# A fused decoder on one core: the next group's preparation and the previous group's feed-forward placed between the scan steps of a state space attention, and the mask of a cross attention carried as a 65th contraction row

**Trace summary.** One profiled execution on the slowest core, in us unless ns is written; L12 is line 12 of the kernel. 1 busy time (PEld: TensorE's weight loads), 2 busy tenths in 40 slices (PEclk: granted clock), 3 DMA queues, 4 the chain that ended last, 5 costly groups with the idle time before them and its releaser, 6 DMA issues. The chain is left out here.

```text
span 9587.4 us, 174050 instructions
## 1 busy us (share of the span) xinstructions
PE 7370.5 (77%) x67520; PEld 4504.5 (47%) x67520; DVE 5391.9 (56%) x9461; ACT 3617.1 (38%) x5636; POOL 1646.3 (17%) x1861
## 2 busy tenths in 40 slices
PE   2236668888885399998995899984777499988997
PEld 1015436666553266665554566651333145544554
DVE  6733376666663477774222777754665454545444
ACT  0022334444444166665222466662111143442221
POOL 0000000000002322221000322221332211212332
PEclk6556767777796599999996899996888797889998
DMA  0010010000015444442001444430000165640000
GB/s 8 0 33 16 15 23 17 18 17 17 18 24 150 138 109 108 106 102 79 0 0 44 104 104 107 109 74 9 0 0 0 32 130 108 131 93 5 4 9 7
DMA packets 594061, 495.47 MB, mean 52 GB/s; under 512 B 262410, under 2 KB 487618, under 8 KB 591682
## 3 DMA queue, kind: packets, MB, share of 16 engines
q1 hardware_dynamic: 584518, 482.14, 20.9%
q10 hardware_dynamic: 8928, 4.68, 0.2%
HBM read 420.87 MB, written 65.32 MB: 51 GB/s over the span
## 5 line engine op out<-in xcount | busy, mean ns | idle before, releaser
L2722 DVE TENSOR_REDUCE L_xattn_mx<-L_xattn_pm 128x1 f32<-128x386 f32 (+2 forms) x4000 | 2068.3, 569 | 821.7 <-PE L_xattn_pm L2582 451.9
L2690 ACT ACTIVATE L_xattn_E<-L_xattn_sc 128x800 f32<-128x800 f32 (+2 forms) x1664 | 1329.6, 837 | 939.4 <-PE L_xattn_sc L2627 748.3
L2582 PE MATMUL L_xattn_pm<-L_xattn_k,L_xattn_qb 128*128 128x386 bf16 (+2 forms) x4000 | 1239.2, 352 | 247.1 <-POOL L_xattn_qb L2521 148.7
L2627 PE MATMUL L_xattn_sc<-L_xattn_QS,L_xattn_KS 128*128 128x200 bf16 (+4 forms) x9728 | 1081.1, 242 | 46.6 <-ACT L_xattn_E L2690 45.9
L2612 PE MATMUL L_xattn_po<-L_xattn_E,L_xattn_v 128*9 128x100 f32 (+4 forms) x32768 | 925.0, 254 | 0.4 <-ACT L_xattn_E L2690 0.3
L2627 PEld LDWEIGHTS L_xattn_sc<-L_xattn_QS,L_xattn_KS 128*128 128x128 bf16 (+2 forms) x9728 | 695.3, 101 | 428.5 <-issue 227.9
L2612 PEld LDWEIGHTS L_xattn_po<-L_xattn_E,L_xattn_v 128*9 128x9 f32 (+4 forms) x32768 | 668.2, 93 | 210.4 <-issue 133.5
L2582 PEld LDWEIGHTS L_xattn_pm<-L_xattn_k,L_xattn_qb 128*128 128x128 bf16 (+1 forms) x4000 | 378.6, 99 | 644.4 <-DVE L_xattn_mx L2722 308.2
L2690 ACT ACTIVATE L_xattn_E<-L_xattn_sc,L_xattn_biasT 128x800 f32<-128x800 f32 (+1 forms) x384 | 355.2, 927 | 497.5 <-PE L_xattn_sc L2627 497.3
L2531 POOL COPY L_xattn_v<-L_xattn_kv 128x1408 f32<-128x1408 f32 x96 | 130.5, 1359 | 1997.8 <-PE L_xattn_po L2612 1957.5
L1341 POOL TENSOR_TENSOR l3a_hc<-l3a_hs,l3a_prm 128x400 f32<-128x400 f32 x256 | 268.8, 1051 | 615.1 <-DVE l3a_hs L1383 615.1
(11 more groups left out here) (606 smaller groups left out, 13049.4 us busy)
## 6 DMA issues: line engine op xcount, KB each, us to landing
L_xattn_KS<-kparts SPq DMA_DIRECT2D x576, 361.0 KB
L_xattn_kv<-in_ctx_dram SPq DMA_DIRECT2D x96, 704.0 KB
kparts<-skeys_part SPq DMA_DIRECT2D x32, 1083.0 KB
L_xattn_k<-kparts SPq DMA_DIRECT2D x96, 361.0 KB
skeys_kc<-in_ctx_dram SPq DMA_DIRECT2D x32, 704.0 KB
L_xattn_QS<-L_xattn_qparts SPq DMA_DIRECT2D x768, 12.5 KB
L_xattn_KS<-L_xattn_ownparts SPq DMA_DIRECT2D x384, 25.0 KB
l1a_kdram<-l1a_kd SPq DMA_DIRECT2D x64, 117.2 KB
```

The source lines that it names most:

```text
L2582: ins = nc.tensor.matmul(pm[bank][0:r, 0:width], qb16[p][:, w * 128:w * 128 + r], k16[p][:, cols], start=True, stop=own)
L2627: ins = nc.tensor.matmul(sc[n % 2][0:r, at:at + GC], KS[p][:, g, first[j]:first[j] + r], QSw[p][:, g * GC:(g + 1) * GC], start=True, stop= ...
L2690: nc.scalar.activation(E[n % NE][0:r, :].rearrange("s (e w) -> s e w", e=2), src, ACT.Exp, bias=0.0 if own else biasT[0:r, j, bass.ds(b, 1 ...
L2722: nc.vector.reduce_max(mx[p][0:r, w, c:c + 1], pm[bank][0:r, 0:min(KW, KEYS - c * KW)], AX).then_inc(z["emptied"], 1)
```

**Starting point.**

| | before |
|---|---|
| time, median of 3 | 9531.57 us (9505.56 to 9579.81) |
| profiled execution | 9589.12 us, span 9587.4 us |
| mean granted TensorE clock | 0.833 |
| busy: TensorE matmul / VectorE / ScalarE / GpSimd | 7370.5 / 5391.9 / 3617.1 / 1646.3 us |
| state space attention, VectorE's first and last instruction of the groups | about 6644 to 7542 us of the span |
| last cross attention, its batches | about 7700 to 8590 us of the span |

**Task.**

```python
def _L3_attn_ref(x, A_log, g1, g2, W_in, W_param, W_out, W_ffn1, b_ffn1, W_ffn2, b_ffn2):
    z = _rmsnorm(x, g1)
    xz, gate = jnp.split(jnp.einsum('btd,ed->bte', z, W_in), 2, axis=-1)
    xz = jax.nn.silu(xz)
    params = jnp.einsum('btd,pd->btp', xz, W_param).reshape(Bsz, Tlen, GROUPS, 1 + 2 * D_STATE)
    ...  # delta (softplus), b and c, each repeated over the 16 channels of a group
    A = -jnp.exp(A_log)
    deltaA = jnp.clip(delta[..., None] * A, -10.0, 10.0)
    expA = jnp.exp(deltaA)
    frac = jnp.where(jnp.abs(deltaA) < 0.0001, delta[..., None], (expA - 1.0) / (A + 1e-12))
    Bu = frac * (b * u[..., None])          # u is xz
    # scan over the time steps: h = expA_t * h + Bu_t ; y_t = sum(h * c_t)
    y = y_ssm * jax.nn.silu(gate)
    x = x + jnp.einsum('bte,de->btd', y, W_out)
    h2 = _rmsnorm(x, g2)
    return x + jnp.einsum('btf,df->btd', jax.nn.silu(jnp.einsum('btd,fd->btf', h2, W_ffn1) + b_ffn1), W_ffn2) + b_ffn2

def _L3_xattn_ref(memory, query, seq_mask, b):     # memory: 32 x 1444 x 256 (keys, values), 8 heads of 16
    logits = jnp.einsum('bhqd,bhkd->bhqk', Q, K) + b[0]
    logits = logits + -1e+30 * (1.0 - mask)
    weights = jax.nn.softmax(logits, axis=-1)
    out = jnp.einsum('bhqk,bhkd->bhqd', weights, V)
```

**Modification.** In the state space attention all buffers that live from a group's preparation into its scan become two, and the loop over groups is unrolled. It now runs in slots -1 to 8: slot t holds the 32 scan steps of group t, and between these steps stand the output projection and feed-forward of group t-1 and the norm, projections and softplus of group t+1. The drop stands 4 steps behind the pick (3 before), over 6 state buffers (4 before). In the last cross attention the maximum pass has 8 windows of 100 rows, one head each. The keys are stored as two halves of 64 rows side by side, each with the mask as row 65, the queries of a half are stored with a row of ones, and the second matmul is gone; two short DMA copies of the mask row replace one. The other cross attentions keep their form.

```diff
-    HB, LAG = 4, 3
+    LAG = 4
...
+        HB = 6
+        pg = [pt[:, 512 * p:512 * p + GT] for p in range(2)]
...
+        xz = [s.sb(f"xz{p}", [128, 4, GT]) for p in range(2)]
+        prm = [s.sb(f"prm{p}", [128, 3, 2, GT]) for p in range(2)]
+        ea, fr = [[s.sb(f"{n}{p}", [128, 2, GT]) for p in range(2)] for n in ("ea", "fr")]
+        sp_, dl = [s.sb(n, [128, 2, GT]) for n in ("sp", "dl")]
...
+        has = lambda g: 0 <= g < NG
+        SLOTS = range(-1, NG + 1)
...
+            def inner(t, n):
+                o = fill(uses(t, "in", n))
+                if n == 0:
+                    pe.wait_ge(normed, t + 2)
+                nc.tensor.matmul(o, winT[:, n * 128:(n + 1) * 128], za[:], start=True, stop=True).then_inc(filled, 1)
+            def params(t, n):
+                u = uses(t, "par", n)
+                o = fill(u)
+                if n == 0:
+                    pe.wait_ge(drained, u - 2)
+                kind, h = n // 2, n % 2
+                for j in range(2):
+                    ins = nc.tensor.matmul(o, wparT[:, j, h, kind, :], xz[(t + 1) % 2][:, j, :], start=(j == 0), stop=(j == 1))
+                ins.then_inc(filled, 1)
...
+            def drop_(m):
+                n = m % NS
+                pe.wait_ge(used, m + 1)
+                if n == 0 and m:
+                    pe.wait_ge(gated, m // NS)
+                nc.tensor.matmul(py[n % 2][:, 0:GT], drop[:, n // 2, :], hc[m % HB][:], start=(n < 2), stop=(n >= NS - 2)).then_inc(dropped, 1)
+            for t in SLOTS:
+                for n in range(NS):
+                    if has(t):
+                        pick_(t, n)
+                    if LAG <= t * NS + n < NG * NS + LAG:
+                        drop_(t * NS + n - LAG)
+                    if has(t - 1):
+                        if n == 4:
+                            out(t)
+                        if n == 6:
+                            mean(t, "x1")
+                        if n in (8, 9):
+                            ff1(t, 2 * n - 16)
+                            ff1(t, 2 * n - 15)
+                        if n == 10:
+                            ff2(t)
+                    if has(t + 1):
+                        if n == 7:
+                            mean(t, "x")
+                        if n in (10, 11):
+                            inner(t, 2 * n - 20)
+                            inner(t, 2 * n - 19)
+                        if 12 <= n < 18:
+                            params(t, n - 12)
...
+            for t in SLOTS:
+                if has(t - 1):
+                    square1(t)
+                if has(t + 1):
+                    square(t)
+                if has(t - 1):
+                    root1(t)
+                if has(t + 1):
+                    root(t)
+                for c in range(FC if has(t - 1) else 0):
+                    ffsilu(t, c)
+                if has(t + 1):
+                    for n in range(4):
+                        silu(t, n)
+                    nc.scalar.preload_act_table_set("natural_log_exp_and_others")
+                    copy(t, 0)
+                    copy(t, 1)
+                    softplus(t)
+                    for n in range(2, 6):
+                        copy(t, n)
+                    decay(t)
...
+            def clip(t):
+                p = (t + 1) % 2
+                dve.wait_ge(soft2, t + 2)
+                if t >= 1:
+                    dve.wait_ge(scanned, t * NS)
+                link(nc.vector.scalar_tensor_tensor(out=dl[:], in0=prm[p][:, 0], scalar=0.0, in1=sp_[:], op0=ALU.max, op1=ALU.add))
+                link(nc.vector.tensor_scalar(ea[p][:], dl[:], alog[:, 2:3], -10.0, ALU.mult, ALU.max))
+                nc.vector.tensor_scalar(sp_[:], ea[p][:], -1e-4, None, ALU.is_gt).then_inc(clipped, 1)
+            def fraction(t, part):
+                p = (t + 1) % 2
+                if part == 0:
+                    dve.wait_ge(exped, t + 2)
+                    link(nc.vector.tensor_scalar(fr[p][:], ea[p][:], -1.0, alog[:, 3:4], ALU.add, ALU.mult))
+                if part == 1:
+                    link(nc.vector.tensor_tensor(dl[:], dl[:], fr[p][:], ALU.subtract))
+                if part == 2:
+                    link(nc.vector.tensor_tensor(dl[:], dl[:], sp_[:], ALU.mult))
+                if part == 3:
+                    link(nc.vector.tensor_tensor(fr[p][:], fr[p][:], dl[:], ALU.add))
+                if part == 4:
+                    dve.wait_ge(drained, uses(t, "par", 4))
+                    link(nc.vector.memset(ea[p][:].rearrange("p h (b t) -> p h b t", t=L)[:, :, :, 0], 0.0))
+                    nc.vector.tensor_tensor(fr[p][:], fr[p][:], prm[p][:, 1], ALU.mult).then_inc(ready, 1)
...
+            for t in SLOTS:
                 for n in range(NS):
-                    if n + 1 < NS:
-                        bu_(n + 1)
-                    dve.wait_ge(q["bued"], i * NS + n + 1)
-                    if n >= HB:
-                        dve.wait_ge(q["used"], i * NS + n - HB + 1)
-                    nc.vector.tensor_tensor_scan(hs[n % HB][:], ea[:, n % 2, :], bu[n % 2][:], 0.0, ALU.mult, ALU.add).then_inc(q["scanned"], 1)
-                dve.wait_ge(q["dropped"], (i + 1) * NS)
-                for h in range(2):
-                    ins = nc.vector.tensor_tensor(ym[:, h, :], py[h][:, 0:GT], xz[:, 2 + h, :], ALU.mult)
-                ins.then_inc(q["gated"], 1)
-                dve.wait_ge(q["outed"], i + 1)
-                nc.vector.tensor_tensor(x1[:], pw[:, 0:GT], x, ALU.add).then_inc(q["x1ed"], 1)
-                dve.wait_ge(q["rooted"], 2 * i + 2)
-                nc.vector.tensor_tensor(z[:], x1[:], r[:], ALU.mult).then_inc(q["normed"], 1)
-                dve.wait_ge(q["x1ed"], i + 1)
-                link(nc.vector.tensor_tensor(x1[:], x1[:], x, ALU.add))
-                dve.wait_ge(q["ffouted"], i + 1)
-                nc.vector.scalar_tensor_tensor(out=x, in0=pw[:, 0:GT], scalar=cols[:, 2:3], in1=x1[:], op0=ALU.add,
-                                               op1=ALU.add).then_inc(q["added"], 1)
-                dve.wait_ge(q["added"], i + 2)
-                assert at[0] == CH, at[0]
+                    if has(t):
+                        m = t * NS + n
+                        if m == 0:
+                            bu_(0)
+                        if m + 1 < NG * NS:
+                            bu_(m + 1)
+                        dve.wait_ge(bued, m + 1)
+                        if m >= HB:
+                            dve.wait_ge(used, m - HB + 1)
+                        nc.vector.tensor_tensor_scan(hs[m % HB][:], ea[t % 2][:, n % 2, :], bu[n % 2][:], 0.0, ALU.mult, ALU.add).then_inc(scanned, 1)
+                    if has(t - 1):
+                        if n == 3:
+                            gate(t)
+                        if n == 5:
+                            add1(t)
+                        if n == 7:
+                            norm1(t)
+                        if n == 11:
+                            add2(t)
+                    if has(t + 1):
+                        if n == 8:
+                            norm(t)
+                        if n == 17:
+                            clip(t)
+                        if 18 <= n < 23:
+                            fraction(t, n - 18)
...
-    NW = -(-HQ // 128)
+    WQ = 128 if own else L
+    KR = D if own else D // 2 + 1
...
-                sp.dma_start(k16[p][:, 0:S], k["kparts"][bass.ds(b, 1), 0, :, :].rearrange("o d s -> (o d) s")).then_inc(landed_a[p], 16)
-                if not own:
-                    sp.dma_start(br[p][:], bias16_d[bass.ds(b, 1), :]).then_inc(landed_a[p], 16)
+                if own:
+                    sp.dma_start(k16[p][:, 0, 0:S], k["kparts"][b, 0]).then_inc(landed_a[p], 16)
+                else:
+                    sp.dma_start(k16[p][0:D // 2], k["kparts"][b, 0].rearrange("(n d) s -> d n s", n=2)).then_inc(landed_a[p], 16)
+                    sp.dma_start(k16[p][D // 2:KR], bias16_d[b:b + 1, :].unsqueeze(1).to_broadcast([1, 2, S])).then_inc(landed_a[p], 16)
...
-                                              qT[:, bass.ds(b * L, L)].unsqueeze(1).to_broadcast([D, H, L]),
-                                              headof[:].unsqueeze(2).to_broadcast([D, H, L]), ALU.mult)
+                    nc.gpsimd.tensor_copy(k16[p][:, 0, S:KEYS], kS[:, bass.ds(b * L, L)])
+                R, HR = (D, H) if own else (D // 2, H // 2)
+                for n in range(D // R):
+                    d, h = slice(n * R, (n + 1) * R), slice(n * HR, (n + 1) * HR)
+                    ins = nc.gpsimd.tensor_tensor(qb16[p][0:R].rearrange("d (h t) -> d h t", t=L)[:, h, :],
+                                                  qT[d, bass.ds(b * L, L)].unsqueeze(1).to_broadcast([R, HR, L]),
+                                                  headof[d, h].unsqueeze(2).to_broadcast([R, HR, L]), ALU.mult)
+                    if n + 1 < D // R:
...
```

(192 more changed lines are left out.)

62 lines of the change are left out of this document (16 added, 46 removed).

**Outcome.** Change in run time: -2.5%.

| | before | after |
|---|---|---|
| time, median | 9525.62 us (4 runs) | 9293.77 us (9281.43 to 9304.47, 4 runs) |
| ratio, 95% interval | | 0.9747 [0.9705, 0.979] |
| profiled execution | 9589.12 us | 9287.9 us, span 9285.5 us |
| state space attention: first norm product to last write on VectorE | 897 us | 722 us |
| last cross attention: first to last exp of the batches | 867 us | 767 us |

The kernel became faster by 2.5%, by the ratio 241 us of 9525.62 (200 to 281 by the interval); the two medians lie 232 us apart. The profiled execution of before lay some 60 us above its median, so the 302 us between the two profiled spans are more than the change is worth. 176 of them lie in the state space attention and 100 in the last cross attention; the stretches before, between and behind the two give the other 26 us.

A forecast was written before the change was run, and what follows sets the result against it. VectorE's floor and TensorE's in-order queue set the scan slots, TensorE the last cross attention. State space 901 to 668 us, 220 of 233 booked, plus 140: 360 together, about 9172; predicted 9175 us, range 9075 to 9310.

The forecast's parts named there:

- 220 and 140, 360 together: Gains booked: 220 us in the state space attention, 140 us in the last cross attention's 32 batches, 360 us in all.
- The serial chain, not an engine, bounds a group: State space attention: a group takes 112.65 us, no engine fills it; the chain moves between neighbouring groups' scan steps.
- The floor of a slot is VectorE's 68.5 us, and TensorE's queue brings it to 78: State space attention: VectorE's work is the floor; TensorE's in-order queue holds picks up, giving 78 us for each of 8 slots.
- The first preparation and the last tail stay in the open: State space attention: these two are not overlapped and cost 112.65 - 68.5, about 44 us once.
- TensorE bounds the cross attention, and 18 fewer matmuls give 5.6 to 8.8 us a batch: Last cross attention: TensorE busy 192 of 200 us; each matmul saved is 0.31 us at full clock, 0.49 at half.
- Longer waits for fetches leave 4.4 us of that: Last cross attention: shorter batches lengthen TensorE's DMA waits, so 4.4 us a batch is kept, 140 us in 32.
- A busier TensorE could be granted half clock through the scan and lose it all: Scan, strongest way to the other side: TensorE's 81.4 us become 138, kernel about 9600 us; slower by over 1%: 0.02.

**Why the direction was right and a third of the gain did not come.**

The main cause of the measured outcome is the state space attention: with the next group's preparation and the previous group's feed-forward laid between the scan steps, its period fell from 112.65 to 88.8 us, and with this part alone the kernel took 0.9812 of its time [0.978, 0.9845], 179 us less. The new cross attention alone gave 0.9908 [0.9881, 0.9936], 88 us. Forecast were 220 and 140, 360 together; both came, each short, and the whole change gave 241 us (200 to 281). The time of 9293.77 us lies inside the stated range of 9075 to 9310 us, near its upper end, since both gains came short.

- *The serial chain, not an engine, bounds a group, and laying it between the scan steps of the neighbours takes it off the path.* Right. VectorE's first product of the norm is 112.65 us from the same one of the next group before, and 88.8 after, with 64 to 69 us of VectorE's work in either.
- *The floor of a slot is VectorE's 68.5 us, and TensorE's queue brings it to 78.* The mechanism was right and the size wrong: 88.8 us. This is the step that failed. From the first scan step's product to the end of the last scan the eight slots took 681 us (the first has no feed-forward in it and the last no preparation, so the mean is below 88.8), where 624 were forecast. VectorE waits some 20 us of a slot for picks, for two reasons, each shown by a run that moves it. First, TensorE's queue is in order, and at the start of a slot it stood 5.29 us at the first drop, which needs the gating that VectorE does only after scan step 3; with the gating after step 1 the wait fell to 1.38 us, the slot to 83.3 to 84.0, and VectorE's waits for picks from 160.0 us in all to 127.3. Second, TensorE is crowded in the middle of a slot: a step with a pair of parameter matmuls takes it 2.69 us, four matmuls of 0.67, where VectorE takes 1.96 alone; with four pairs moved to later steps (and the decay's exponential ahead of their copies) the slot fell to 85.4 us and these waits to 125.1. These two are 8.4 of the 10.8 us above the forecast if they add, which was not tried together; the rest was not taken apart. More such waits stand further into the slot (3.26 us at the mean matmul of the second norm in the run with the earlier gating).
- *The first preparation and the last tail stay in the open, about 44 us.* Right: 722 us between the first norm product and the last write, less the 681 of the scan steps, leave 41.
- *TensorE bounds the cross attention, and 18 fewer matmuls give 5.6 to 8.8 us a batch.* Right as to TensorE: its busy time fell from 815 us (the old cross attention in the run with the new state space attention, clock 0.90) to 635 (clock 0.83), 5.6 us a batch. But then it no longer set the time: it stood idle for 132 of 767 us.
- *Longer waits for fetches leave 4.4 us of that.* Right in kind, but the waits were put too small: of the 4.4 us, 2.8 came (88 us in 32 batches), or 2.3 by the batches themselves, which got 72 us shorter. The wait at the first maximum matmul of a batch rose from 16.7 us in all (10 times) to 117.5 (27 times), and TensorE ran at a lower clock behind each. The wait was for the values, which share a semaphore with the keys and the mask; counted apart, the wait went, the 32 batches fell from 767 to 698 us (mean clock 0.88 where it was 0.83) and the kernel from 0.9747 to 0.9658 of the time of before. About half of the wait came back at the score matmuls, as 53.1 us for the queries' stack.
- *A busier TensorE could be granted half clock through the scan and lose it all.* It was not: the granted clock of a slot is 0.94, and was 0.85 in a group before. There it was 1.00 in the scan steps (6795 to 6840 us of the span) and lower in the serial chain, where TensorE pauses between short bursts (0.67 from 6737 to 6757 us, 0.50 from 6850 to 6860).

The clock fell behind each of the 27 waits for a fetch: behind one of 5.09 us it was 0.50 from 7694 to 7704 us, and 1.00 just ahead of it. The Trainium skill, "TensorE: Matmul & The Clock Gate", section on HAM oscillation, describes this pattern: a wait for a DMA between groups of matmuls makes the next group start at the lower clock. The trace agrees with it by these two stretches. How long the clock stays down is another matter: in the profile of the kernel before, behind a pause of 1.70 us at 7957 us, it was still at 0.50 from 7961 to 8069 us with TensorE busy all the time, and no run here shows why.

**What to carry to other kernels.**

When a serial chain is laid between the steps of a loop, price the slot by the in-order queue that gets the additions: walk its order and ask of each entry which engine's queue position releases it, and how many steps the rest of the loop can run while it stands. Here one such entry cost 5 us of a slot of 89, and moving its producer two steps up returned them. And when a stage is shortened, look at what each semaphore counts: a matmul that waits for four transfers and reads two of them pays for the slowest as soon as the stage is short enough.

**What the runs showed of the hardware beside that.**

A scan on VectorE took 0.98 us where GpSimd stood still, and 1.36 where GpSimd's product of the step before still ran at its start. In the timeline of VectorE and GpSimd after the change:

```profile
6776.14 1.03 POOL L1456 TENSOR_TENSOR l3a_hc<-l3a_hs,l3a_prm 128x400 f32<-128x400 f32 x1 [1.66 <-DVE l3a_hs L1540]
6777.77 0.98 DVE L1540 TENSOR_TENSOR_SCAN l3a_hs<-l3a_ea,l3a_bu 128x400 f32<-128x400 f32 x1
...
6790.36 0.96 DVE L1490 TENSOR_TENSOR l3a_fr<-l3a_fr,l3a_dl 128x800 f32<-128x800 f32 x1
6790.52 1.69 POOL L1456 TENSOR_TENSOR l3a_hc<-l3a_hs,l3a_prm 128x400 f32<-128x400 f32 x1 [0.93 <-DVE l3a_hs L1540]
...
6795.93 1.03 POOL L1456 TENSOR_TENSOR l3a_hc<-l3a_hs,l3a_prm 128x400 f32<-128x400 f32 x1 [0.93 <-DVE l3a_hs L1540]
6796.44 1.36 DVE L1540 TENSOR_TENSOR_SCAN l3a_hs<-l3a_ea,l3a_bu 128x400 f32<-128x400 f32 x1
```

The product in turn took 1.69 us where an 800-column product of VectorE ran beside its start, and 1.03 in the two other rows. So VectorE's busy time is no fixed floor: the slots in which it waits for TensorE, and so meets GpSimd less often, show 64.2 us of it where a group before showed 68.5, and the 256 scans took 304.7 us in all where they took 340.1. No run here changed this alone. The Trainium skill, "SBUF — State Buffer", section on the two separate sides, says that VectorE and GpSimd share a port pair, and that an operation of VectorE with two inputs in SBUF, as these have, and one of GpSimd that reads SBUF cannot hold it together: the first has it for its whole instruction and the other blocks. The rows agree in that each takes longer beside the other, by 0.38 and 0.66 us. Blocking to the end of the other's instruction would by the recorded starts have cost 0.52 and 0.80, so they do not show the whole of it.
